# Two layers of attention and a mixture of experts: the last two batches routed one by one

## What was changed

- Batches 6 and 7 are groups of their own now. Batch 6 is routed within attention's last steps, and its four scatters follow those of batches 4 and 5. Only batch 7 is routed between expert tiles, with arrays of half the width. The early table still rests on batches 0 to 5 and still has 17 tiles (`COUNTED`).
- Batch 7's four scatters stand one by one, each in front of a y scatter, n = 5 to 8.
- The first two groups (batches 0 to 3) are routed over more steps (`AFTER`): turned two steps after u0 and not one, the logits taken at step 4, the largest chosen at the end of that step, the second at the end of the next, ranked at 6 and given slots at 7 (before: 3, 3, 3, 3, 4). Their scatters move with them, still one tile a step. The other groups keep their steps.
- The early table is made at the end of step `PLACED`, and the first three experts are staged a step later.
- `copy_y` uses the register that `stage_weights` has loaded for the same tile. The late table is made in three parts.

The names of the same lines are moved by the edit: L675 is L688 after, L708 is L728, L1066 is L1098. In the cut diff a line of "..." marks what is left out; layer 1's list has the same edits as layer 0's.

```diff
-GROUPS = ((0, 1), (2, 3), (4, 5), (6, 7))
+GROUPS = ((0, 1), (2, 3), (4, 5), (6,), (7,))
 LATE = len(GROUPS) - 1
+COUNTED = 2
 TILES = [(2 * g[0], 2 * g[-1] + 2) for g in GROUPS]
-EARLY = -(-(P * TOPK * TILES[LATE][0] - E * (P - 1)) // P)
+AFTER = (dict(turn=2, copy=3, gate=3, logits=4, second=5, rank=6, slots=7), dict(turn=1, copy=2, gate=2, logits=3, second=3, rank=3, slots=4))
+PLACED = (38, 33)
+EARLY = -(-(P * TOPK * TILES[COUNTED][1] - E * (P - 1)) // P)
...
+        def due(l, u, work):
+
+            for u0, q in FROM[l].items():
+                if u - u0 == AFTER[q >= COUNTED][work]:
+                    return q
+            return -1
...
                 t0, t1 = TILES[q]
-                per = 2 if q == LATE - 1 else 1
-                for t in range(t0 + per * (u - u0 - 4), t0 + per * (u - u0 - 3)):
+                per = 2 if q >= COUNTED else 1
+                n = u - u0 - AFTER[q >= COUNTED]["slots"]
+                for t in range(t0 + per * n, t0 + per * n + per):
...
+            def ready_row(l, t, q):
                 m = ms[l]
                 pool.wait_ge(m["slotted"], 2 * q + 2 + 1)
                 pool.wait_ge(m["normed"], t + 1 + 1)
                 pool.wait_ge(m["paired"], t + 1 + 1)
                 own_wait()
+
+            def scatter_row(l, t, k):
+
+                pool.indirect_dma_start(out=xbuf[l][:, :], out_offset=bass.IndirectOffsetOnAxis(ap=sloti[:, k, t:t + 1], axis=0),
+                                        in_=rsc[:, t % SLOTS, k, :], in_offset=None).then_inc(rows_out[t // 2 % 4], 16)
+
+            def scatter_rows(l, t, q):
+
+                ready_row(l, t, q)
...
                 for n in range(ET):
-                    if n == LATE_ROWS:
-                        for t in range(*TILES[LATE]):
-                            scatter_rows(l, t, LATE)
+                    if 0 <= n - LATE_ROWS < TOPK * size(LATE):
+                        t, k = divmod(n - LATE_ROWS, TOPK)
+                        ready_row(l, TILES[LATE][0] + t, LATE)
+                        scatter_row(l, TILES[LATE][0] + t, k)
...
+            of_tile = {}
+
             def stage_weights(l, n):
-                e = dve.value_load(eid[0:1, n:n + 1], min_val=0, max_val=E - 1)
+                of_tile[n] = dve.value_load(eid[0:1, n:n + 1], min_val=0, max_val=E - 1)
                 if n >= STAGED:
                     dve.wait_ge(ms[l]["h_active"], n - STAGED + 2)
-                dve.tensor_copy(w1s[n % STAGED][:], w1[:, ds(e * W1, W1)]).then_inc(ms[l]["staged"], 1)
+                dve.tensor_copy(w1s[n % STAGED][:], w1[:, ds(of_tile[n] * W1, W1)]).then_inc(ms[l]["staged"], 1)
...
             for c, s in STEPS0:
                 u = 4 * c + s
-                if group(0, u - 3) >= 0:
-                    q = group(0, u - 3)
+                q = due(0, u, "logits")
+                if q >= 0:
                     take_logits(0, q, ring_banks(0, q))
+                if q >= COUNTED:
                     choose(0, q, 0)
                     choose(0, q, 1)
-                if group(0, u - 4) >= 0:
-                    q = group(0, u - 4)
+                q = due(0, u, "slots")
+                if q >= 0:
                     give_slots(0, q, bank0("rank", q))
-                    if q == LATE - 1:
-                        place_early(0, bank0("count", q))
-                        stage_first(0)
-                        used_early(0)
                 if s == 3 and inside(c + 2):
                     turn(c + 2)
                 if s == 1 and inside(c - 3):
                     round_turned(c + 1)
                 if s == 0 and inside(c + 2):
                     norm(c + 2)
+                if 0 <= due(0, u, "logits") < COUNTED:
+                    choose(0, due(0, u, "logits"), 0)
+                if 0 <= due(0, u, "second") < COUNTED:
+                    choose(0, due(0, u, "second"), 1)
                 if group(0, u) >= 0:
                     norm_rows(0, group(0, u))
                 if s == 2 and inside(c - 2):
                     normalise(c - 2)
                 if s == 3 and inside(c):
                     split_max(c)
+                if u == PLACED[0]:
+                    place_early(0, bank0("count", COUNTED))
+                if u == PLACED[0] + 1:
+                    stage_first(0)
+                    used_early(0)
             norm_rows(0, LATE)
...
-                late = [ps[:, 3, :], ps[:, 2, :]]
+                late = [ps[:, 3, :]]
                 def copy_y(n):
-                    e = dve.value_load(eid[0:1, n:n + 1], min_val=0, max_val=E - 1)
+                    e = of_tile.pop(n)
                     dve.wait_ge(m["y_ready"], n + 2)
...
-                    if n == 9:
-                        place_late(l, ps[:, 3, :], 1)
-                    if n == 10 and l == 0:
+                    if n in (9, 10):
+                        place_late(l, ps[:, 3, :], n - 8)
+                    if n == 11 and l == 0:
                         dve.tensor_tensor(wts[:, 0, :], top[:, 1, :], top[:, 0, :], ALU.subtract).then_inc(m["weighed"], 1)
```

98 lines of the change are left out of this document (54 added, 44 removed).

## The computation

```python
# layer 0: attention, 16 heads of 8, causal, softmax; then 8 experts, top 2
scores = einsum('bqhd,bkhd->bhqk', rope(q), rope(k)) * scale   # masked above the diagonal
out = einsum('bhqk,bkhd->bqhd', softmax(scores), v) @ Wout + bout
logits = xn @ gate_W                 # xn: layernorm of x's rows
# per row: the two largest logits name two experts; their softmax weighs
y = sum_over_the_two(w_e * (gelu(xn @ W1[e] + b1[e]) @ W2[e] + b2[e]))   # plus a shared part
# layer 1: attention in segments with carried states, then 8 experts, top 2, again
```

## Where the time went without the edit

| what | value |
|---|---|
| median of three runs | 698.48 us (697.9 to 698.69) |
| the profiled execution | 696.03 us |
| its span, first to last instruction | 694.3 us |
| PE busy | 508.1 us, 73% |
| DVE busy | 391.0 us, 56% |
| POOL busy | 283.5 us, 41% |
| ACT busy | 270.4 us, 39% |
| mean granted TensorE clock | 0.823 |

### Profiler output for the unedited kernel

One profiled execution on the slowest core, in us unless ns is written; L12 is line 12 of the kernel. 1 busy time (PEld: TensorE's weight loads), 2 busy tenths in 40 slices (PEclk: granted clock), 3 DMA queues, 4 the chain that ended last, 5 costly groups with the idle time before them and its releaser, 6 DMA issues.

```text
span 694.3 us, 14210 instructions
## 1 busy us (share of the span) xinstructions
PE 508.1 (73%) x4388; PEld 405.2 (58%) x4388; DVE 391.0 (56%) x1215; ACT 270.4 (39%) x751; POOL 283.5 (41%) x383
## 2 busy tenths in 40 slices
PE   1579998897884776996008578998878776859990
PEld 0456665565543666996007455766656455759990
DVE  3387688867665442543795234566675764513333
ACT  0115553344341534666002134553453423426660
POOL 2224443364365154555000325352764642454551
PEclk9999899698776797998556669898898956979996
DMA  6995000000000221221997000000000002212216
GB/s 197 309 320 239 2 1 1 1 25 8 10 25 28 60 56 51 72 71 35 351 310 292 0 1 1 2 1 1 17 18 10 24 17 52 63 47 63 75 44 193
DMA packets 28408, 53.71 MB, mean 77 GB/s; under 512 B 4848, under 2 KB 24240, under 8 KB 27280
## 3 DMA queue, kind: packets, MB, share of 16 engines
q1 hardware_dynamic: 23792, 43.36, 19.5%
q0 software_dynamic: 4544, 9.45, 4.0%
HBM read 42.31 MB, written 29.81 MB: 104 GB/s over the span
## 4 chain that ended last, share of the span: by engine, by line
PE 36%; issue 31%; DVE 14%; SPq 6%; POOL 3%; DMA 3%; another core or an unknown queue 3%; ACT 2%; DVEq 1%; POOLq 0%; ACTq 0%
PE ps L1784 10%; PE ps L1792 9%; PE ps L1912 3%; SPq L555 2%; PE ps L1897 2%; PE ps L1873 2%; DMA YB<-ybuf 1%; PE ps L1923 1%; DVE SH L1115 1%; PE ps L1775 1%; PE ps L1924 1%; DVE X L1228 1%; PE ps L1955 1%; POOL probs L749 1%
## 5 line engine op out<-in xcount | busy, mean ns | idle before, releaser
L708 POOL DMA_INDIRECT ybuf<-yt,xg x78 | 76.9, 986 | 107.6 <-DVE yt L1066 73.2
L1410 ACT ACTIVATE probs<-ps,w1s 128x128 f32<-128x128 f32 x312 | 89.2, 371 | 66.5 <-PE ps L1784 43.2
L1784 PE MATMUL ps<-xgT,w1s 128*128 128x128 f32 x624 | 90.6, 292 | 20.7 <-issue 8.5
L1784 PEld LDWEIGHTS ps<-xgT,w1s 128*128 128x128 f32 x624 | 82.9, 207 | 23.4 <-issue 17.1
L1792 PE MATMUL ps<-w,probs 128*128 x624 | 85.6, 283 | 0.0
L1792 PEld LDWEIGHTS ps<-w,probs 128*128 128x128 f32 x624 | 79.0, 199 | 0.0
L836 DVE TENSOR_REDUCE negm<-ps 128x2 f32<-128x512 f32 (+1 forms) x96 | 60.3, 684 | 29.6 <-PE ps L1622 25.6
L675 POOL DMA_INDIRECT xbuf<-rsc,sloti x64 | 62.7, 979 | 21.2 <-issue 16.2
L622 POOL TENSOR_SCALAR_AFFINE_SELECT probs<-probs 128x512 f32<-128x512 f32 x64 | 39.3, 639 | 73.8 <-ACT probs L1334 73.8
L1334 ACT ACTIVATE probs<-ps 128x512 f32<-128x512 f32 x96 | 50.9, 601 | 42.8 <-PE ps L1645 42.6
L1066 DVE TENSOR_TENSOR yt<-ps,bias 128x128 f32<-128x128 f32 x78 | 22.7, 291 | 75.6 <-PE ps L1792 40.0
(11 more groups left out here) (276 smaller groups left out, 1113.0 us busy)
## 6 DMA issues: line engine op xcount, KB each, us to landing
xbuf<-in_c_pads SPq DMA_DIRECT2D x16, 1122.0 KB, 19.2
xg<-xbuf SPq DMA_DIRECT2D x78, 66.0 KB
w<-in_w SPq DMA_DIRECT2D x2, 2064.0 KB, 35.9
w<-in_w SPq DMA_DIRECT2D x2, 2048.0 KB, 40.3
YB<-ybuf SPq DMA_DIRECT2D x8, 512.0 KB, 5.6
ybuf<-yt,xg POOLq DMA_INDIRECT x78
X<-in_x SPq DMA_DIRECT2D x4, 256.0 KB, 3.6
probs<-in_c_sel SPq DMA_DIRECT2D x2, 512.0 KB, 6.4
```

The lines of the kernel that those rows point to most:

```text
L708: pool.indirect_dma_start(out=ybuf[l][:, :], out_offset=bass.IndirectOffsetOnAxis(ap=xg[n % AHEAD][:, D:D + 1].bitcast(I32), axis=0), in_= ...
L1410: ins = act.activation(hidT[n % 3][:, c * P:(c + 1) * P], ps[:, q, c * P:(c + 1) * P], ACT.Gelu if l == 0 else ACT.Relu, bias=w[:, FF + c: ...
L1784: mm = pe.matmul(ps[:, n % 2, c * P:(c + 1) * P], w[:, c * P:(c + 1) * P], xgT[n % 2][:], start=True, stop=True)
```

## A guess before measuring

Bound: in the experts, POOL's scatter row delaying PE's signals, and DVE's pitch before it; in attention, PE's waits for routing. Experts -7.6, slow routing -8.4, moved scatters +2 sum to -14.0 from 698.48: 684.5 us, range 668 to 697.

## Timing with the edit

The edit saved 3.5% of the run time.

The changed kernel takes 671.21 us (median of four runs, 663.86 to 672.99) where the kernel before takes 698.19: a ratio of 0.9646 (95% interval 0.959 to 0.9701). Set beside the kernel before a second time, on the chip of the last four runs, it is 0.9673 (0.962 to 0.9727).

> The changed kernel as it is, on the chip of the next runs, so that they can be set beside it: ratio to before 0.965.

The account below looks back on a forecast made before the run.

Parts of the forecast that it names:

- The hole and its cause: Expert tiles 10 to 12: back-to-back POOL scatters delay PE's signals; splitting the row removes the stall, -9.4 us a layer.
- The price of the pairs: Experts: each late scatter directly behind a y scatter still delays PE's signals, four pairs at 1.2 us, +4.8 a layer.
- Batch 6's scatters: Start of the experts: batch 6's four scatters fall upon the first tiles, two pairs at 1.2 us, +2.4 a layer.
- The register: Expert tiles where DVE sets the pitch: no register load ahead of the y copy, 0.6 us for six tiles, -3.6 a layer.
- The slow routing: Attention, first two groups: choosing in pieces of some 1.3 us removes five PE waits for DVE, -8.4 us in all.
- The start and the scatters of the second group: First expert tile's turn later behind batch 6's work, +2.0 us a layer; later scatters share POOL with masks, +1 a layer.
- Pairs hold nothing: Rival: a pause behind every second scatter is enough, so both scatter-pair prices fall away; 670.1 us, chance 0.12.
- The hole stays: Rival: late routing at tile 10, not scatters, causes the stall in the experts, which remains; 688.9 us, chance 0.08.
- The holds only move: Slower rival: alternating scatters delay PE's signals nearly as long, and batch 6's four add a new delay; 708.5 us, chance 0.10.
- That the slow routing gives nothing: Rival: in attention, PE's waits for the first groups' routing come back at the new places; 692.9 us, chance 0.14.

Follow-up runs that it names:

- the paused row: Kernel before, its eight late scatters still in one row but with six tiny POOL memsets behind each, a pause of about 1 us: ratio 1.0112.
- the run with four in a row: Changed kernel with batch 7's four scatters in a row again ahead of y scatter 5, not one by one: ratio 0.9659.

## Looking back

### Why the prediction was right and where it was off

- **The hole and its cause** (-9.4 a layer): right, and the paused row shows it. What I called the hold, scatters that follow each other without a pause, is what holds. The rule of the Trainium skill ("SBUF — State Buffer", section "Who interferes with whom"), that PE and ACT wait on no one and that a DMA never contends with a compute engine, is about SBUF's ports and does not cover what the trace shows: PE's products run on, but the signal that one has ended arrives late. In one thing my reading of the earlier trace rows was wrong: ACT's wait of 10.38 us is for tile 9 and not for tile 10. Two activations follow each other behind it, and PE's next product is tile 11's. PE and ACT of the kernel before:

```profile
253.88 1.13 PE L1784 MATMUL ps<-xgT,w1s 128*128 128x128 f32 x8 [1.45 <-issue]
...
266.81 1.17 ACT L1410 ACTIVATE probs<-ps,w1s 128x128 f32<-128x128 f32 x4
```

Tile 9's product ended at 255.01, so its signal was 10.6 us late, which makes the case stronger: in the steady stretch (tiles 11 to 19 of the same timelines) ACT starts 0.04 us after the end that the profile gives for a product. Whether a port or some other path is held, no run shows.
- **The price of the pairs** (+4.8 a layer): over-sized. From tile 9 to tile 16 the changed kernel lost 6.1 us less than before in layer 0 and 6.4 in layer 1, so of the 9.4 some 3.2 were given back. The gain needs the four scatters fewer; that they alternate isn't shown to add to it (the run with four in a row).
- **Batch 6's scatters** (+2.4 a layer): over-sized most. In layer 0 they hold the first tiles as I wrote, but tile 3 comes only 0.7 us later; in layer 1 (0.4 us) they end before the first product. I had priced two pairs as if PE could never catch up; my reading is that the three staged tiles are a cover.
- **The register** (-3.6 a layer): -3.1 and -3.6 between tiles 3 and 9, together with the narrower routing. But alone, in either kernel, it is worth 1 to 2 us a layer at the end, by runs that don't set it clear of zero.
- **The slow routing** (-8.4): 8 to 10 by the run that undid it. The step that made the choice, pieces of 1.3 us that DVE's slack hides, holds: at the new places PE waits for no choice, and for maxima 0.4 us at most. But the sum came out by luck, since the earlier trace rows has five waits where the first two groups have nine of over 1 us in the kernel before. The missing four:

```profile
117.16 0.67 PE L1705 MATMUL ps<-xnT,wq 128*128 128x256 f32 x2 [2.29 <-DVE negm L836]
...
165.13 0.63 PE L1558 MATMUL ps<-misc,rsc 128*128 128x128 f32 x4 [2.75 <-DVE negm L836]
...
517.92 0.66 PE L1558 MATMUL ps<-misc,rsc 128*128 128x128 f32 x4 [1.63 <-DVE rsc L904]
...
529.00 0.24 PE L1594 MATMUL ps<-picked,onesb 128*128 128x24 bf16 x3 [1.92 <-DVE picked L943]
```

The 2.29, the 2.75, the 1.63 and the 1.78 of the earlier trace rows stand behind `norm_rows`, which the change leaves in its place. These waits haven't gone: the first is there as before (2.27), the others moved to PE's next step that needs DVE, and in layer 1 they grew. Layer 1 of the changed kernel, then layer 0 in its second setting (seven other profiles have that wait too, 2.8 to 3.5; the one in the section on the result, by chance, doesn't):

```profile
459.96 1.23 PE L1995 MATMUL ps<-vst,pkt 32*128 32x128 f32 x14 [2.51 <-DVE X L1260]
...
501.71 1.23 PE L1995 MATMUL ps<-vst,pkt 32*128 32x128 f32 x14 [3.82 <-DVE X L1260]
```

```profile
158.50 0.35 PE L1675 MATMUL ps<-keys,qst 32*128 32x256 f32 x1 [2.83 <-DVE negm L856]
```

The five at the gating and choosing (1.20, 1.60, 2.10, 1.69, 1.92) have gone; they sum to 8.5, near my 8.4. That these waits alone make the 8 to 10 isn't shown.
- **The start and the scatters of the second group** (+2 a layer and +1): the sum of 6 was near the 5.4 of the profiles, by luck. In layer 0 it was 0.8 and in layer 1 4.6, of which 4.2 was SyncE's wait (without it the stretch is 18.6 for 22.8); no run shows the scatters' term apart. I counted DVE's stretch to 231.3 and PE's wait for the residual, and missed that the residual had moved past SP's queue as well.
- **The rivals.** "Pairs hold nothing" gave 670.1, next to the measured 671.2, and is wrong in its mechanism: the waits of 2.4 to 3.1 us are there. The range reached so far down for this rival alone, so that it held the time is in part luck. "The hole stays" fell with the paused row. "The holds only move" fell here, but it is what happened to the kernel with pauses, where the y scatters made the new row. That the slow routing gives nothing fell with the run that undid it.

The terms of the experts were thus 5.1 us too small in sum (-16.7 where -9.4 -3.6 +4.8 +2.4 gives -5.8 a layer, -11.6), by the two prices of holds. The whole miss is 11 us by the ratio (24.7 gained where 14.0 were summed) and 13 by the median (684.5 to 671.2); the rest of it is spread between attention, where single profiles differ by 9 us for the same code as the granted clock does, and the intervals of the ratio; I can't settle it further. The parts undone one by one close on the whole: 13 to 15 us for the split with its alternation, 8 to 10 for the slow routing and 2 to 4 for the register are 23 to 29, where the ratios give 23 to 25.

### What to carry to other kernels

Here a queue that issued DMAs back to back stalled engines that never touch it: look for waits with a nameless releaser that end when a row of issues ends, shorten or break the row, and check what piles up behind it. Breaking a row also delays its last element, so find who waits for that one (here a gather nine tiles on) before choosing the spacing: halving the row was worth more than spreading it. Before profiles of two kernels are compared stretch by stretch, compare the granted clock of the stretches. When a step moves later, list every engine that waits for its semaphore, also in lines that the change doesn't touch.

### What the hardware showed

- A scatter of 128 rows takes POOL 0.96 us, and the next one starts 0.30 later. In a long row of them a signal of PE was seen 10.6 us late, and ACT and DVE went on together 1 to 2 us after the row's end. A pause of 1.25 to 1.8 us between scatters leaves nothing of it, nor do the gaps of 0.9 us of the steady stretch; gaps of 0.43 us did not break a row. y scatters in a row hold too (4.3 and 4.6 us).
- Not every row holds: the eight of the earlier trace rows did not, nor those at the same place in the changed kernel, with PE sending few signals there; and in rows that hold, some signals pass at once. What decides that stays open.
- One stretch of attention, the same code, took 90.8 us at a mean granted TensorE clock of 0.92 and 99.6 us at 0.79.
